# Recurrence and coupling network issued side by side, and six similarity blocks moved into the second layer's end

**Trace summary.** How to read it: one execution, slowest core, us unless ns; L and a number is a source line. 1 busy time by engine, 2 the same in 40 slices (tenths; PEclk the granted TensorE clock), 3 DMA queues, 4 the chain that set the end, 5 groups by cost and what they waited for, 6 DMA issues and landing times.

```text
span 3127.2 us, 44946 instructions
## 1 busy us (share of the span) xinstructions
PE 2449.9 (78%) x16656; PEld 1461.4 (47%) x16656; DVE 1975.8 (63%) x3475; ACT 1760.5 (56%) x2969; POOL 862.6 (28%) x452
## 2 busy tenths in 40 slices
PE   4588787886878868887788777887788887878877
PEld 2255354553545535455354443544445444454544
DVE  5546676576755767467674676736767377772755
ACT  4446556465555645566455665646655475553644
POOL 0114151141502315033150322404233041420532
PEclk9799898998989989998899988999888998889989
DMA  2001000110001001000010100001010010100110
GB/s 71 0 25 29 14 21 13 35 26 18 19 11 39 23 18 30 18 22 23 21 26 18 25 23 21 23 18 25 22 25 20 18 28 19 25 19 21 33 28 16
DMA packets 49467, 72.69 MB, mean 23 GB/s; under 512 B 6480, under 2 KB 23248, under 8 KB 48976
## 3 DMA queue, kind: packets, MB, share of 16 engines
q1 hardware_dynamic: 49232, 69.57, 8.7%
HBM read 33.90 MB, written 4.19 MB: 12 GB/s over the span
## 4 chain that ended last, share of the span: by engine, by line
PE 45%; DVE 20%; issue 17%; ACT 12%; POOL 4%; SPq 0%; DVEq 0%; DMA 0%; ACTq 0%; POOLq 0%
PE ps L547 6%; PE ps L399 5%; PE ps L668 4%; PE ps L559 3%; PE ps L630 3%; PE ps L675 3%; ACT big L783 3%; PE ps L642 3%; PE ps L620 2%; PE ps L585 2%; PE ps L586 2%; ACT L783 2%; POOL work L1545 2%; DVE den L1405 2%; PE ps L503 2%
## 5 line engine op out<-in xcount | busy, mean ns | idle before, releaser
L783 ACT ACTIVATE big<-ps 128x512 f32<-128x512 f32 x896 | 495.2, 596 | 491.5 <-PE ps L585 163.0
L1549 POOL TENSOR_TENSOR work<-work,big 128x1024 f32<-128x1024 f32 x128 | 303.8, 2374 | 1436.2 <-DVE big L1385 1426.6
L1545 POOL TENSOR_TENSOR work<-work,rden 128x1024 f32<-128x1024 f32 x128 | 245.7, 1920 | 665.2 <-DVE rden L1407 665.2
L1390 DVE TENSOR_REDUCE ssq<-big 128x16 f32<-128x1024 f32 x128 | 155.1, 1212 | 159.2 <-ACT big L783 158.8
L1553 POOL TENSOR_TENSOR work<-work,rn 128x1024 f32<-128x1024 f32 x128 | 249.4, 1948 | 10.0
L642 PE MATMUL ps<-ff,layer_w 128*128 128x128 f32 x1024 | 167.5, 315 | 78.4 <-DVE y L1412 62.3
L668 PE MATMUL ps<-work,mlp_w 128*128 128x512 f32 (+1 forms) x384 | 205.3, 669 | 25.3 <-ACT work L783 24.6
L642 PEld LDWEIGHTS ps<-ff,layer_w 128*128 128x128 f32 x1024 | 153.9, 224 | 119.3 <-issue 110.6
L1405 DVE TENSOR_REDUCE den<-work 128x8 f32<-128x1024 f32 x128 | 155.8, 1217 | 83.2 <-ACT work L783 82.9
L783 ACT ACT_TABLE_LOAD x158 | 202.7, 1283 | 2.8
L630 PEld LDWEIGHTS ps<-big,v_shift 128*64 128x64 f32 x2048 | 143.1, 147 | 110.4 <-issue 109.5
(11 more groups left out here) (214 smaller groups left out, 5352.1 us busy)
## 6 DMA issues: line engine op xcount, KB each, us to landing
v_shift<-v_win SPq DMA_DIRECT2D x240, 128.0 KB, 2.3
layer_w<-in_layers SPq DMA_DIRECT2D x64, 256.0 KB, 3.3
mlp_w<-in_mlps SPq DMA_DIRECT2D x16, 533.0 KB, 3.7
x_in<-in_x SPq DMA_DIRECT2D x8, 512.0 KB, 4.7
out<-work SPq DMA_DIRECT2D x8, 512.0 KB, 3.7
big<-in_table SPq DMA_DIRECT2D x1, 2048.0 KB, 9.9
front_w<-in_front SPq DMA_DIRECT2D x1, 1408.0 KB, 5.6
work<-in_mask SPq DMA_DIRECT2D x1, 256.0 KB, 4.0
```

What stands on the lines that cost most here:

```text
L783: return nc.scalar.activation(out, in_, func, **more)
L1545: add(p, p, each(rden[:, i % 2, :], P), ALU.mult).then_inc(p_norm.sem, 1)
L1549: add(rot[:, i % 2, :], rot[:, i % 2, :], rot_sin, ALU.add).then_inc(rot_sum.sem, 1)
```

**Timings so far.**

| | before |
|---|---|
| median of 3 | 3129.37 us (3128.78 to 3129.74) |
| profiled execution / its span | 3128.99 us / 3127.2 us |
| PE busy | 2449.9 us (78%) |
| DVE busy | 1975.8 us (63%) |
| ACT busy | 1760.5 us (56%), of it 202.7 us in 158 table loads |
| POOL busy | 862.6 us (28%) |
| mean granted TensorE clock | 0.897 of full speed |
| chain that ended last | PE 45%, DVE 20%, issue 17%, ACT 12%, POOL 4% |
| largest line of that chain | the similarity matmuls, L547, 6% |

**Computes.**

```python
xn = layernorm(x)                                   # layer 0
k, v, r = xxx @ Wk, xxx @ Wv, sigmoid(xxx @ Wr)     # xxx: layernorm(xn) mixed with its shift
p = max(bb, u + kk); e1 = exp(bb - p); e2 = exp(u + kk - p)
out = (e1 * aa + e2 * vv) / (e1 + e2)               # _wkv, a scan over the tokens
s = xr + sigmoid(rc) * (relu(kc) ** 2 @ Wcv)        # xr = xn + r * wkv, channel mixing behind it
out = xn                                            # _L0_ffn_ref
for _ in range(3):                                  # three cycles
    tf = sigmoid(gelu(gelu(gelu(out@w1+b1)@w2+b2)@w3+b3)@w4+b4)
    out = out + (0.1 + ar * (0.7*gf + 0.3*tf - 0.5) * 2) * twist(out)
x = x + s * silu(out)
xn = layernorm(x)                                   # layer 1
sim = cos(tq) @ cos(tk).T + sin(tq) @ sin(tk).T     # tq, tk: 1024 x 128, theta of Q and K
s = softmax(sim / sqrt(128)) @ V @ Wo.T + bo
for l in range(2):                                  # two layers of windowed attention and an MLP
    xn = xn + local_attention(...) @ wo
    xn = xn + (a * gelu(g)) @ w2 + b2
x = x + s * silu(xn)
```

**Change tried.** Two things are moved. No arithmetic is added or taken out.

- In the front, the products for k, v and r come ahead of the network, and the recurrence's steps stand in the places of cycles 0 and 1. Cycles 0 and 1 get buffers of their own in `ff`. Channel mixing moves from place 61 to 50, the output part from 84 to 73. The halves swap their PSUM banks (`6 + c` becomes `7 - c`).
- Of the 16 similarity blocks of the next batch, six are issued in the second layer: two in its last slot, two after `up(2)`, two after `up(5)`. They use banks 6 and 7. Between the batches stand the other ten. The gated output's turn (`finish`) moves from before block 8 to before block 15. The last tile's output product uses bank 3 in place of 4.

```diff
+        cn_bufs = (ff[:, 0, :], ff[:, 1, 0:HALF], ff[:, 1, HALF:T], ff[:, 2, :])
+        def cn_buffers(cy):
+            return cn_bufs if cy < 2 else (k_c, v_c, aa, e_a)
-        WKV0 = 37
-        CYCLE_AT, SECOND, OUT0 = (17, 27, WKV0 + 14), WKV0 + 24, WKV0 + 47
+        CYCLE_AT, SECOND, OUT0 = (20, 30, 40), 50, 73
+        AHEAD = 6
+        SIMS = [(kt, c) for kt in (6, 7, 0) for c in range(2)] + [(kt, c) for c in range(2) for kt in range(1, 6)]
+        def sim_bank(n):
+            return 6 + n % 2 if n < AHEAD else (n - AHEAD) % 4
...
# TensorE, the front
+                for c in range(2):
+                    yield from place.until(10 + c)
+                    pe.wait_ge(xn_c.sem, xn_c.at(b, c + 1))
+                    pe.wait_ge(mixed.sem, mixed.at(b, c + 1))
+                    product(w("wk"), z_c, c).then_inc(k_ps.sem, 1)
...
+                            else:
-                                pe.wait_ge(xn_c.sem, xn_c.at(b, c + 1))
+                                pe.wait_ge(r_sb.sem, r_sb.at(b, 2))
                             product(w("cn1"), xn, c).then_inc(cn_ps.sem, 1)
...
+            def similarity(b, n):
+                kt, c = SIMS[n]
+                if n == 0:
+                    pe.wait_ge(va_sb.sem, va_sb.at(b, 2))
+                    pe.wait_ge(trig.sem, trig.at(b, 8))
+                if 2 <= n < AHEAD:
+                    pe.wait_ge(sim_exp.sem, sim_exp.at(b, n - 1))
+                if n == AHEAD + 3:
+                    pe.wait_ge(y_done.sem, y_done.at(b * LAYERS, 0))
+                if n >= AHEAD + 4:
+                    pe.wait_ge(sim_exp.sem, sim_exp.at(b, n - 3))
...
             def similarities(b, after):
-                for n in range(2 * NT):
-                    if n == NT and after:
+                for n in range(AHEAD if after else 0, 2 * NT):
+                    if n == 2 * NT - 1 and after:
                         finish(b)
...
# TensorE, the second layer (ScalarE has the Exp of the same blocks)
                     if n == NT + 1:
                         turn_back(0, 1)
+                        if ahead:
+                            similarity(b + 1, 0)
+                            similarity(b + 1, 1)
...
                 up(2)
                 next(aside, None)
+                if ahead:
+                    similarity(b + 1, 2)
+                    similarity(b + 1, 3)
                 turn_back(1, 3)
...
                 up(5)
+                if ahead:
+                    similarity(b + 1, 4)
+                    similarity(b + 1, 5)
...
# VectorE, the front: the recurrence cut into steps
+                for at, c in ((13, 0), (15, 1)):
+                    yield from place.until(at)
+                    recurrence_top(c)
...
+                for at, step_of, c in ((18, recurrence_sum, 0), (19, recurrence_sum, 1), (22, recurrence_parts, 0), (23, recurrence_parts, 1),
+                                       (25, recurrence_values, 0), (26, recurrence_values, 1)):
+                    yield from place.until(at)
+                    step_of(c)
+                yield from network(0)
+                for at, c in ((32, 0), (34, 1)):
+                    yield from place.until(at)
+                    recurrence_out(c)
+                yield from network(1)
+                yield from network(2)
```

More of the change, by code:

```diff
@@ L408, in block0 @@
                     turn4(c, lambda i: xn_tt[:, i, :]).then_inc(xn_ps.sem, 1)
+                for c in range(2):
[3 more added lines that the diff above has]
+                    product(w("wk"), z_c, c).then_inc(k_ps.sem, 1)
                 yield from place.until(12)
-                pe.wait_ge(xn_c.sem, xn_c.at(b, 2))
+                pe.wait_ge(k_sb.sem, k_sb.at(b, 1))
                 pe.wait_ge(mean_done.sem, mean_done.at(b, 1))
                 mm(ps[0:64, 7, 0:1], w("gc1"), mean_c[:, :], start=True, stop=True).then_inc(gc_ps.sem, 1)
+                yield from place.until(13)
+                pe.wait_ge(k_sb.sem, k_sb.at(b, 2))
+                mm(ps[:, 6, :], w("wv"), z_c[:, cols(0)], start=True, stop=True).then_inc(v_ps.sem, 1)
                 yield from place.until(14)
@@ L415, in block0 @@
                 mm(ps[:, 7, 1:2], w("gc2", 64), g1[0:64, :], start=True, stop=True).then_inc(gc_ps.sem, 1)
+                yield from place.until(15)
+                pe.wait_ge(v_sb.sem, v_sb.at(b, 1))
+                product(w("wv"), z_c, 1).then_inc(v_ps.sem, 1)
                 yield from place.until(16)
@@ L418, in block0 @@
                 mm(ps[:, 7, 2:3], w("gc3", 32), g2[0:32, :], start=True, stop=True).then_inc(gc_ps.sem, 1)
+                yield from place.until(17)
+                pe.wait_ge(v_sb.sem, v_sb.at(b, 2))
+                product(w("wr"), z_c, 1).then_inc(r_ps.sem, 1)
+                yield from place.until(18)
+                pe.wait_ge(gc_sb.sem, gc_sb.at(b, 3))
+                product(w("wr"), z_c, 0).then_inc(r_ps.sem, 1)
                 def network(cycles):
                     for cy in cycles:
-                        at = CYCLE_AT[cy]
+                        at, (k_n, v_n, a_n, _) = CYCLE_AT[cy], cn_buffers(cy)
                         for c in range(2):
@@ L454, in network @@
                             for h in range(2):
-                                last = mm(ps[:, 6 + c, h * 256:(h + 1) * 256], cn4_half[rows, h, :], aa[rows, 0:256], start=True, stop=True)
+                                last = mm(ps[:, 7 - c, h * 256:(h + 1) * 256], cn4_half[rows, h, :], a_n[rows, 0:256], start=True, stop=True)
                             last.then_inc(cn_ps.sem, 1)
@@ L460, in network @@
                             product(twist, xn, c).then_inc(cn_ps.sem, 1)
[L462 to L476, removed]
+                yield from network(range(CYCLES))
                 for c in range(2):
@@ L736, in layer_part, with batch @@
                 next(aside, None)
-            def batch(b, aside):
+            def batch(b, aside, more):
                 middle_part(b, aside)
                 for l in range(LAYERS):
-                    layer_part(b * LAYERS + l, b, l, aside)
+                    layer_part(b * LAYERS + l, b, l, aside, more and l + 1 == LAYERS)
                 for _ in aside:
@@ L760, in _ @@
             with pe.Fori(0, B - 1) as b:
-                batch(b, block0(b + 1))
+                batch(b, block0(b + 1), True)
                 similarities(b + 1, after=True)
-            batch(B - 1, iter(()))
+            batch(B - 1, iter(()), False)
             finish(B)
@@ L819, in block0 @@
                 fn(g1[0:64, :], ps[0:64, 7, 0:1], ACT.Gelu, bias=v("gc_b1", 64), scale=1.0 / T).then_inc(gc_sb.sem, 1)
+                yield from place.until(14)
+                act.wait_ge(v_ps.sem, v_ps.at(b, 1))
+                fn(v_c[:, cols(0)], ps[:, 6, :], ACT.Copy).then_inc(v_sb.sem, 1)
                 yield from place.until(15)
@@ L822, in block0 @@
                 fn(g2[0:32, :], ps[0:32, 7, 1:2], ACT.Gelu, bias=v("gc_b2", 32)).then_inc(gc_sb.sem, 1)
+                yield from place.until(16)
+                act.wait_ge(v_ps.sem, v_ps.at(b, 2))
+                fn(v_c[:, cols(1)], ps[:, 6, :], ACT.Copy).then_inc(v_sb.sem, 1)
+                for c in range(2):
+                    act.wait_ge(wkv[c].sem, wkv[c].at(b, 3))
+                    fn(e_a[:, cols(c)], e_a[:, cols(c)], ACT.Exp).then_inc(wkv_exp.sem, 1)
+                    fn(e_b[:, cols(c)], e_b[:, cols(c)], ACT.Exp).then_inc(wkv_exp.sem, 1)
                 yield from place.until(17)
@@ L825, in block0 @@
                 fn(tg[:, :], ps[:, 7, 2:3], ACT.Tanh, bias=dv("half_gc_b3"), scale=0.5).then_inc(gc_sb.sem, 1)
[L826 to L845, removed]
-                                act.wait_ge(wkv[c].sem, wkv[c].at(b, 15))
-                            elif cy:
-                                act.wait_ge(cycle[c].sem, cycle[c].at(b, 3 * cy))
-                            fn(e_a[:, cols(c)], ps[:, 6 + c, :], ACT.Tanh, bias=dv("half_cn_b4"), scale=0.5).then_inc(cn_sb.sem, 1)
@@ L850, in block0 @@
-                yield from network((0, 1))
-                for c in range(2):
-                    yield from place.until(WKV0 + 1 + c)
-                    act.wait_ge(k_ps.sem, k_ps.at(b, c + 1))
-                    fn(k_c[:, cols(c)], ps[:, 6 + c, :], ACT.Copy).then_inc(k_sb.sem, 1)
-                for c in range(2):
-                    yield from place.until(WKV0 + 3 + c)
-                    act.wait_ge(v_ps.sem, v_ps.at(b, c + 1))
-                    fn(v_c[:, cols(c)], ps[:, 6 + c, :], ACT.Copy).then_inc(v_sb.sem, 1)
-                    act.wait_ge(wkv[c].sem, wkv[c].at(b, 3))
-                    fn(e_a[:, cols(c)], e_a[:, cols(c)], ACT.Exp).then_inc(wkv_exp.sem, 1)
-                    fn(e_b[:, cols(c)], e_b[:, cols(c)], ACT.Exp).then_inc(wkv_exp.sem, 1)
@@ L862, in block0 @@
-                for c in range(2):
-                    yield from place.until(WKV0 + 5 + c)
-                    act.wait_ge(r_ps.sem, r_ps.at(b, c + 1))
```

(80 more changed lines are left out.)

128 lines of the change are left out of this document (59 added, 69 removed).

**Forecast.** TensorE alone was taken to bound the kernel between batches, and no engine to be full in the drains. Seven times 10.5 us (3.5 boundary, 7 front) and 14 us once make 87 us, so 3042 us, between 2995 and 3095.

**Outcome.** New time over old: 1.0066, so slower.

The changed kernel takes 3149.48 us (median of 8 runs, 3137.32 to 3157.84) against 3129.07 us: ratio 1.0066, 95% interval 1.0051 to 1.0082. It is slower by 20 us, 0.7%.

The account below looks back on a forecast made before the run.

Parts of the forecast that it names:

- the price of the slots in the first layer: First layer: the recurrence leaves the drain for the slots, 8 us off the drain and 4 us given back in slots.
- strongest contrary case: VectorE's recurrence and theta steps stretch each layer's slots by some 8 us; with added table loads about 3150 us; slower 0.06.
- The similarity blocks: Boundary between batches: six blocks taken out save 7.6 us each time; their place in the drain costs about 3 us.
- The later turn of the gated output: Boundary between batches: the output's later turn may cost 1 us more, leaving 3.5 us a batch from the moved blocks.
- The second layer: Theta's reduction and Sin fall into the slots ahead: 7 us off the drain, 4 us given back in the slots.
- The first front: First batch's front, running alone: matmuls and Gelus of cycles 0 and 1 go beside the recurrence, 14 us saved once.

**Why the prediction was wrong.**

**What was forecast.** 3042 us, faster by 87 us, made of 3.5 us a batch from the six similarity blocks, 7 us a batch from the front, and 14 us once. Measured were 3149.48 us, slower by 20 us.

**The main cause.** The words first. A layer's "slots" are the seven steps over token tiles in which GpSimd works too. Its "drain" is what follows, with the last tiles and the MLP. The front's new order lengthens the slots of the first layer by 22.3 us a batch, from 91.0 to 113.3 us, seven times. Alone, with all 16 similarity blocks left between the batches, it made the kernel 3213.93 us against 3127.96 us, 86 us slower. Moving six blocks into the second layer, with the later turn of the output, gave back 64 us.

**The step that failed is the price of the slots in the first layer.** The forecast had 8 us off the drain and 4 us back in the slots. The drain gave 10.7 us, and the slots took 22.3. Seven times the 18.3 us between 4 and 22.3 is 128 us, more than the whole miss of 107 us. The recurrence stood in the drain, where GpSimd mostly rests (9.7 us busy of 72), and came into the slots, where GpSimd is busy 41 us of 91. The 4 us had no working of its own, and no term for GpSimd. The same 30 operations had 25.2 us of duration in the drain and 36.0 us in the slots. Three parts make up the 22.3 us:

- VectorE held by GpSimd. A difference of two 128x512 operands took 0.69 us in the drain. In the slots, with GpSimd running, it took 2.65 us. Cut to 8 columns it still took 2.29 us, and ended 0.02 us after GpSimd's operation. VectorE's time above the least of each kind rose from 5.3 to 19.6 us a batch in these slots. With GpSimd's operations cut to an eighth or less in both orders, that excess was 1.6 us and the slots' price 13.5 us: 8.8 us of the 22.3 go with GpSimd. That cut also brings GpSimd's results sooner, so not all of the 8.8 us need be blocking. In that form the whole change made the kernel faster, 2944.47 against 2999.21 us.
- VectorE's plain work. Taken at its least durations, it grew from 61.1 to 84.0 us a batch in the slots, and the engine was busy 96.9 us of 115.1 in the second batch (61.7 of 91.0 before). With GpSimd cut, cutting the recurrence's VectorE operations to 8 columns as well took 6.3 us more off the slots (99.7 to 93.4 us).
- A rest of 7.2 us (93.4 against 86.2 us), which no run isolates. ScalarE's busy time in the slots is 7.6 us higher in the changed order (74.17 against 66.55 us), with 13 table loads in both. The recurrence's Exps and Tanhs and the third network cycle stand in the program order of these slots now. That they are the rest is argued and not shown. TensorE's granted clock is not the rest: with these cuts it was 0.95 in the changed order's slots and 0.92 in those of the order before. In the two full kernels it was 0.87 and 0.91, with TensorE busy 82.69 and 74.70 us for nearly the same count of matmuls. No run separates how much of the first two parts comes by way of this.

The Trainium skill, page "SBUF — State Buffer", section "SBUF: two separate sides", calls the port pair of VectorE and GpSimd "an exclusive lock, not a bandwidth split". It says that an operation of VectorE in a two-port mode takes part in it, and one with two SBUF inputs when the GpSimd operation reads SBUF, and that whoever starts first keeps it for the whole instruction. The trace agrees: 8 columns took 2.29 us beside a GpSimd sum of 2.34 us, and GpSimd's sum took 3.22 us behind a scan of VectorE.

**The way to the other side was named, its number was luck, and its chance was too low.** The prediction's strongest contrary case was that VectorE's recurrence and theta steps stretch each layer's slots by some 8 us, which with added table loads brings about 3150 us. The stretching is what happened, but not by these terms: it was 22.3 us in the first layer and 4.7 us in the second, the drains gave part of it back, and the table loads came out at 257 and 258. That 3150 us lies next to the measured 3149.48 us is luck. GpSimd was not in that case either. A slower kernel was given 0.06. The page already showed GpSimd with 28% of the span, and the trace has most of that in the slots. A trace line by line would have shown that a step's duration depends on where it stands: before the change, a 128x512 scaling took 2.58 us in the first slot against 0.48 us at the least. That row was not read.

**The similarity blocks: right direction, too small.** A block was priced at 1.26 us by dividing the chain's two pieces, 13.73 and 6.44 us, by 16. A block has four matmul records, and the first piece shows 32, which is eight blocks and 1.72 us each. The second piece was cut off by the end of the stretch that was read, 560 us. The blocks ran on to 567.46 us. Six are 10.3 us, and the stage from the last sum to the first product with V did fall by 10.3 us. Their place in the drain was priced at 3 us and cost nothing that shows: 62.6 us a batch without them, 61.7 with them. TensorE was busy 39.34 us there without them and 45.23 us with them, at a granted clock of 0.78 and 0.86.

**The later turn of the gated output cost 3.9 us a batch, not 1.** The stage from the first product with V to the first layer's slots grew from 25.1 to 29.0 us, and stayed at 25.1 us when the turn was put back with all blocks. With the later turn, VectorE ends one pass of the loop over batches just as TensorE starts the products with V. From VectorE's branch at the end of the pass to its first instruction of the next it takes 4.2 to 4.5 us in both kernels, but before the change this time passed beside similarity blocks. VectorE's first reciprocal for the products with V now comes 5.0 us behind the first of them, in place of 2.0 us. The load of the next input, 4.89 us, starts later too, and adds some 0.7 us of waiting.

**The second layer: the drain gave less, the slots took what was said.** Off the drain 7 us were expected and 3.7 came. The slots took 4.7 us where 4 were expected. With GpSimd's operations cut in both orders, the slots were 1.6 us shorter in the changed order than in the order before, so this price too goes with GpSimd.

**The first front: right in kind, 9.1 us in place of 14.** Recurrence and network do go side by side there. But six table loads of 1.28 us, where ScalarE changes between Exp, Ln and Gelu, stand on the chain up to the end of the first network cycle. Before, two stood on the chain from 36 to 87 us. Four more are 5.1 us, about what is missing. No run isolates them.

**A term that was left out.** The last batch, which has no next front beside it, became 5.7 us shorter in the profiled execution. With all blocks and the output's turn put back it was 0.6 us shorter. Which of the edits gives the rest was not isolated.

**What to carry to other kernels.**

Price a VectorE operation by where it will stand, not by where it stood. With two SBUF inputs it took as long as the GpSimd operation beside it, with 512 columns and with 8. A 128x512 scaling in SBUF was held in the same way. Look in the trace for the same shape beside a busy GpSimd before moving work out of a stretch where GpSimd rests. When dividing a chain's piece by a count, check how many records one unit of work leaves. When a step is postponed to the end of a loop's pass, look at what its engine has to do next: here some 4.4 us from one pass to the next came to stand in front of the next batch's first products. Follow also which buffer it frees and which load waits for that.

**What the runs showed of the hardware that was not expected.**

The time that a small VectorE operation waits beside GpSimd does not shrink with its size. With two SBUF inputs and 8 columns it took 0.17 us alone and 2.29 us beside GpSimd, 13 times as much. Cutting 30 VectorE operations a batch from 512 to 8 columns took only 2.7 us of 19.6 off the excess in the first layer's slots. The scores' reduction from PSUM, which has one input, kept its mean: 1.215 us before and 1.216 us after, in slots where others took up to 3.8 times their least.

From VectorE's branch at the end of a pass of the batch loop to its first instruction of the next pass it takes 4.2 to 4.5 us, in the kernel before and in the changed one. It shows only when the engine is needed in that time.
